# Projections of a retention layer from tokens split into two float32r parts, and per-image output products

## The chip, the cores and the metric

The kernel runs on one core of one Trainium2 chip. The metric is the device time of one execution in microseconds (us). Before the change three runs gave a median of 1262.3 us (1261.14 to 1263.84). Faster, the same or slower is told from such runs of both kernels.

## The reference

Four images of 64 channels and 64 x 64 pixels, with 32 text tokens each, are turned into 4 x 4128 tokens of width 64 and go through four residual layers on LayerNorm:

```python
h = concat([tok(x), txt(x_txt)], axis=1)          # (4, 4128, 64)
h = h + attn(layernorm(h))                        # tied attention over the 4 images
h = h + moe_gelu(layernorm(h))                    # 8 experts, top 2
h = h + retention(layernorm(h), W_Q, W_K, W_V)
h = h + moe_relu(layernorm(h))                    # 8 experts, top 2
```

The change is in the retention, which for a sequence `z` of one image is

```python
Q, K, V = xpos_rope(z @ W_Q), xpos_rope(z @ W_K, downscale=True), z @ W_V
ret = (Q @ K.T) * D            # D[n, m] = 0.96875 ** (n - m) for n >= m, else 0
out = ret @ V
```

## The kernel before

All tokens stay in one on-chip tile `hid`, 128 tokens on the partitions, 33 blocks along the sequence (`NT`), 4 images (`B`). Eleven groups (`NG`) of three blocks (`TG`) are worked on in turn; `steps` calls each engine's `step(g, par, ahead, far)`, where `ahead` is the next group and `far` the one after, so that the LayerNorm and the first products of later groups are made beside the current one. Each engine has its instructions in an order written by hand, and they wait for one another through counting semaphores (`S(name)`); an engine never goes round a waiting instruction.

The stages follow one another: embedding, attention (`gram_pe`, `attn_v`, ...), first experts (`mix1_*`), retention (`ret_*`), second experts (`mix2_*`). The retention processes the 33 blocks in order in chunks, with a running 64 x 64 state per image. For block k = 3g + t:

- `turn` (TensorE, L643) transposes the normalized tokens `zz` of the next group, three transposes for each pair of images; ScalarE's `evac_r` (L1114) copies them to `zt`, channels of two images on the partitions, 64 each.
- `project` (L658) multiplies `zt` by `wqk` (64 x 320: Q and K in two orders of columns, and V), in float32, an image on each half of the array's rows, into four PSUM banks.
- VectorE's `rope` multiplies by the rotary tables, rA (L1006) and rB (L1007); GpSimd adds them to `rot` (L1290); ScalarE's `values` (L1213) copies V to `val` after rB.
- `turn_qk` (L668) transposes `rot`, ScalarE's `turned` (L1217) copies it to `qkT`.
- `scores` (L678) makes Q K^T, VectorE's `mask` (L1012) writes `pmat`; `outputs` (L687, L689) adds state and score products; `key_values` (L696) makes the state's increment; VectorE's `add` (L1017) and `update` (L1029, L1035) bring them into `hid` and `state`.

`ln_norm` (L354) finishes the LayerNorm of the next group, in the step t=0 of the current one. On TensorE the order in a step is scores(t), outputs(t-1), key_values(t), turn (t = 0, 1), turn_qk(t+1), project(t+2).

Each float32 matmul appears as two records in the trace, a float32r matmul and a transpose as one.

## Time and profile before

| | us |
|---|---|
| median of 3 runs | 1262.3 |
| the profiled execution, own time | 1263.84 |
| its span in the profile | 1261.8 |
| TensorE busy (PE) | 1093.3 |
| weight loads busy (PEld) | 619.0 |
| VectorE (DVE) | 730.5 |
| ScalarE (ACT) | 423.5 |
| GpSimd (POOL) | 300.2 |

All durations below come from that one execution; its own time is 2.0 us above its span. The retention lies between 703 and 890 us of the span. Of the 40 equal slices of the page, those in the middle of it have a granted clock of TensorE of 0.9 of full speed or more, the one in which it begins 0.8 and the one in which it ends 0.5. A row of the timeline has the start, the length, the engine, the line of the kernel, the operation, output and inputs, the shapes, how many such instructions are merged (x4), and in brackets how long the engine had been idle and whose work ended that.

### The profile page before, as it was taken

How to read it: one execution, taken by the hardware profiler on the slowest of the kernel's cores; microseconds unless marked ns; L12 is line 12 of the kernel's file. 1: busy time of each engine (PE TensorE's matmuls, PEld its weight loads, DVE VectorE, ACT ScalarE, POOL GpSimd, SP SyncE). 2: the span in 40 equal slices, each digit the busy share in tenths (PEclk: the TensorE clock that was granted, in tenths of full speed). 3: DMA queues.
4: the chain of work that ended last, by engine and by line, in shares of the span. 5: the costliest groups of instructions: out<-in, count | busy, mean ns of one | idle time of the engine just before them, and what ended most of it. 6: DMA issues, size and time to landing. Idle time of an engine off the chain costs nothing.

```text
span 1261.8 us, 15655 instructions
## 1 busy us (share of the span) xinstructions
PE 1093.3 (87%) x5959; PEld 619.0 (49%) x5959; DVE 730.5 (58%) x1413; ACT 423.5 (34%) x629; POOL 300.2 (24%) x193
## 2 busy tenths in 40 slices
PE   2699745579999968998989799998699999999997
PEld 0234334457777733443433477776444444444443
DVE  1899566553444456565657588887344444444442
ACT  1010111123333333444444223332144444444443
POOL 1000087605444421000001244444211111111100
PEclk9799978889999978999999899999599999999998
DMA  8864030000000000000000000000000002000201
GB/s 180 194 151 87 13 66 1 0 3 1 1 1 1 1 25 1 1 1 1 1 1 1 13 26 26 26 26 1 1 1 1 1 2 50 1 1 1 51 1 35
DMA packets 34281, 31.38 MB, mean 25 GB/s; under 512 B 28896, under 2 KB 30560, under 8 KB 32416
## 3 DMA queue, kind: packets, MB, share of 16 engines
q1 hardware_dynamic: 33712, 29.74, 10.6%
q8 instruction: 48, 0.79, 0.3%
q10 hardware_dynamic: 432, 0.59, 0.1%
q14 instruction: 25, 0.20, 0.1%
q0 software_dynamic: 64, 0.07, 0.0%
HBM read 25.53 MB, written 4.82 MB: 24 GB/s over the span
## 4 chain that ended last, share of the span: by engine, by line
PE 65%; DVE 19%; POOL 8%; issue 3%; ACT 3%; DMA 1%; ACTq 0%; SPq 0%; DVEq 0%; POOLq 0%
PE ps L563 11%; PE ps L572 10%; PE ps L297 8%; PE ps L1453 7%; PE ps L503 3%; PE ps L484 3%; PE ps L555 3%; PE ps L308 3%; PE ps L442 3%; DVE hc L914 3%; PE ps L283 2%; POOL zs L1253 2%; POOL ln_rs L384 2%; POOL rot L1290 2%; PE ps L433 2%
## 5 line engine op out<-in xcount | busy, mean ns | idle before, releaser
L384 POOL TENSOR_TENSOR ln_rs<-ln_ve,nhalf 128x12 f32<-128x12 f32 x44 | 100.0, 2273 | 555.7 <-DVE ln_ve L347 342.8
L1185 ACT ACTIVATE hc<-ps 128x768 f32<-128x768 f32 x176 | 133.3, 808 | 168.1 <-PE ps L563 168.1
L958 DVE SCALAR_TENSOR_TENSOR zc<-ztm,ps 128x384 f32<-128x384 f32 x176 | 89.6, 550 | 153.3 <-PE ps L555 153.3
L563 PE MATMUL ps<-zc,gw1x 64*128 64x384 f32 x704 | 139.8, 516 | 0.0
L572 PE MATMUL ps<-hc,gw 128*64 128x384 f32 x704 | 132.8, 499 | 0.0
L914 DVE TENSOR_TENSOR hc<-hact,ps 128x768 f32<-128x768 f32 x88 | 83.9, 953 | 80.9 <-PE ps L494 65.5
L1152 ACT ACTIVATE hact<-ps,fb 128x768 f32<-128x768 f32 x88 | 79.2, 900 | 93.6 <-PE ps L484 93.5
L1453 PE MATMUL ps<-ring,ident 128*128 128x512 f32 x224 | 99.1, 603 | 5.5 <-DVE ring L1549 2.5
L792 DVE TENSOR_TENSOR zs<-sig,ps 128x768 f32<-128x768 f32 x44 | 42.0, 954 | 97.2 <-PE ps L297 97.2
L563 PEld LDWEIGHTS ps<-zc,gw1x 64*128 64x128 f32 x704 | 61.5, 189 | 46.0 <-issue 22.9
L484 PE MATMUL ps<-ztm,fw 64*128 64x384 f32 x352 | 78.3, 523 | 0.0
L503 PE MATMUL ps<-hc,fw 128*64 128x384 f32 x352 | 77.1, 519 | 0.0
L572 PEld LDWEIGHTS ps<-hc,gw 128*64 128x64 f32 x704 | 42.8, 136 | 67.9 <-issue 54.0
L1453 PEld LDWEIGHTS ps<-ring,ident 128*128 128x128 f32 x224 | 43.0, 193 | 61.1 <-issue 52.5
L1290 POOL TENSOR_TENSOR rot<-rA,rB 128x512 f32<-128x512 f32 x33 | 47.8, 1449 | 102.0 <-DVE rB L1007 102.0
L297 PE MATMUL ps<-ztH,wmH 128*128 128x384 f32 x176 | 64.9, 369 | 5.4 <-DVE wmL L784 5.4
L380 ACT ACTIVATE lnbuf<-lnbuf 128x768 f32<-128x768 f32 x44 | 37.1, 842 | 89.4 <-DVE lnbuf L340 74.5
L409 POOL TENSOR_TENSOR lnbuf<-hid,ln_mean 128x768 f32<-128x768 f32 x22 | 32.4, 1473 | 138.0 <-DVE ln_mean L397 138.0
L1549 DVE TENSOR_TENSOR ring<-rows,wdyn 128x2048 f32<-128x2048 f32 x28 | 62.6, 2284 | 1.2 <-PE ps L1453 1.1
L1092 ACT ACTIVATE sig<-ps,bgc 128x768 f32<-128x768 f32 x44 | 39.7, 902 | 62.7 <-PE ps L283 59.9
L297 PE MATMUL ps<-ztL,wmH 128*128 128x384 f32 x176 | 60.4, 343 | 0.0
L297 PE MATMUL ps<-ztH,wmL 128*128 128x384 f32 x176 | 60.2, 342 | 0.0
(206 smaller groups left out, 1832.7 us busy)
## 6 DMA issues: line engine op xcount, KB each, us to landing
rows<-in_x_rows_dram SPq DMA_DIRECT2D x24, 528.0 KB, 11.7
tabc<-in_tables_dram SPq DMA_DIRECT2D x11, 384.0 KB, 3.0
out_dram<-hid SPq DMA_DIRECT2D x8, 384.0 KB, 4.9
xch<-in_x_dram SPq DMA_DIRECT2D x2, 1024.0 KB, 10.5
lnbuf<-in_x_dram SPq DMA_DIRECT2D x2, 1024.0 KB, 21.8
wdyn<-dynamic_weights SPq DMA_DIRECT2D x8, 144.0 KB, 3.1
out_dram<-hid SPq DMA_DIRECT2D x4, 256.0 KB, 3.7
gw<-in_L_ffn_W_dram SPq DMA_DIRECT2D x3, 256.0 KB, 4.5
```

The costliest lines, as they stand in the source:

```text
L297: mm = pe.matmul(ps[:, 2 + 2 * (k % 2) + h, 0:TW], w[:, 2 * i + h, pair, P * mc:P * mc + P], z[:, g, pair, :], start=(n == 0), stop=(n == 5))
L384: p.tensor_tensor(ln_rs[:, par], ln_ve[:, par], nhalf[:, :], ALU.pow).then_inc(S(ph + "rs_ready"), 1)
L484: mm = pe.matmul(ps[:, 2 * (u % 2) + h, 0:TW], fw1[half[h], P * e:P * e + P], ztm[half[h], par, c, :], start=True, stop=True)
L503: mm = pe.matmul(ps[half[h], 6, 0:TW], fw2[:, e, :], hc[:, u % 4, h, :], start=False, stop=(e == 3), skip_group_check=True)
L563: mm = pe.matmul(ps[:, 2 * (u % 2) + h, 0:TW], gw1x[half[h], P * e:P * e + P], zc[half[h], u % 4, :], start=True, stop=True)
L572: mm = pe.matmul(ps[half[h], 6, 0:TW], gw2[:, e, :], hc[:, u % 4, h, :], start=False, stop=(e == 7), skip_group_check=True)
L914: v.tensor_tensor(hc[:, u % 4], hact[:, u % 4], ps[:, 4:6, 0:TW], ALU.mult).then_inc(S("mhc_ready"), 1)
L958: v.scalar_tensor_tensor(zc[:, u % 4, :], ztm[:, par, u // 8, :], 1.0, ps[:, 4 + u % 2, 0:TW], ALU.add, ALU.mult).then_inc(S("xzc_ready"), 1)
L1152: s.activation(hact[:, u % 4], ps[:, b:b + 2, 0:TW], ACT.Gelu, bias=fb1[:, e:e + 1]).then_inc(S("mh_act"), 1)
L1185: s.activation(hc[:, u % 4], ps[:, b:b + 2, 0:TW], ACT.Relu).then_inc(S("xh_act"), 1)
L1290: p.tensor_tensor(rot[:, t, :, :, :], rA[:, :, :, :], rB[:, :, :, :], ALU.add).then_inc(S("rot_ready"), 1)
L1453: mm = pe.matmul(ps[:, base + q, :], ident[:, :], ring[:, k % RING, 8 * q:8 * q + 8, :], start=(n == 0), stop=(n == NTERM - 1))
```

## The change

The normalized tokens are split into a float32r part and the float32r remainder (`zst`, the two side by side, 64 columns each): ScalarE writes the first (`split_s`), VectorE the second (`split_low`). Transposed (`turn`, now one image's block at a time, four to a set, three sets (`SETS`) a group, all in step t=1 and through PSUM bank 7), the two parts lie on the two halves of the partitions. `project` multiplies this stacked tile by `wqkH` and by `wqkL`, the split of `wqk` that GpSimd makes once, on all 128 rows, per image in two pieces of columns: 256 (Q and K) and 64 (V, to a bank of its own). `values` waits for the projection alone. `outputs` makes the state's product per image. The banks of `turn_qk`, `outputs` and `key_values` move; the waits that kept `zz` for the transposes go.

```diff
         wqk = sb("wqk", [P, NQ], F32)
+        wqkH = sb("wqkH", [P, NQ], F32R)
+        wqkL = sb("wqkL", [P, NQ], F32R)
...
-            zt = sb("zt", [P, 2, 2, TW], F32, deep)
+            zst = sb("zst", [P, 2, GT, 2, D], F32R, deep)
+            zt = sb("zt", [P, 2, GT * P], F32R, deep)
...
         def ln_norm(v, ph, g, par):
             v.wait_ge(S(ph + "rs_ready"), g + 1)
-            if ph == "r" and late(g, 2):
-                v.wait_ge(S("rtp_ready"), 2 * g - 2)
-            dst = four(zz[:, par]) if ph == "a" else zz[:, par].rearrange("p (t b d) -> p b t d", b=B, t=TG)
-            v.tensor_tensor(dst, four(cen[:, par]), bc(three(ln_rs[:, par]), D), ALU.mult).then_inc(S(ph + "z_ready"), 1)
+            v.tensor_tensor(four(zz[:, par]), four(cen[:, par]), bc(three(ln_rs[:, par]), D), ALU.mult).then_inc(S(ph + "z_ready"), 1)
...
+        def split_low(v, ph, g, par):
+            v.wait_ge(S(ph + "zh_ready"), g + 1)
+            v.tensor_tensor(zst[:, par, :, 1, :], zz[:, par].rearrange("p (j d) -> p j d", d=D), zst[:, par, :, 0, :].bitcast(F32),
+                            ALU.subtract).then_inc(S(ph + "zl_ready"), 1)
...
-            def turn(g, par, j):
-
-                k = TG * (g - 1) + j + 1
-                if j == 0:
-                    pe.wait_ge(S("rz_ready"), g + 1)
-                if g >= 1:
-                    pe.wait_ge(S("rope_read"), k + 1)
-                    pe.wait_ge(S("val_ready"), k + 1)
-                elif j == 1:
-                    pe.wait_ge(S("rzt_ready"), 1)
-                z = zz[:, par].rearrange("p (t c n) -> p t c n", t=TG, c=2)
-                for t in range(TG):
-                    mm = pe.transpose(ps[:, t, 320:320 + P], z[:, t, j, :], ident[:, :])
+            def turn(g, par, q):
+                if q == 0:
+                    pe.wait_ge(S("rzl_ready"), g + 1)
+                if late(g, 1) or q >= 1:
+                    pe.wait_ge(S("rzt_ready"), SETS * g + q)
+                for j in range(4):
+                    mm = pe.transpose(ps[:, 7, P * j:P * j + P], zst[:, par, 4 * q + j].rearrange("p s d -> p (s d)").bitcast(F32), ident[:, :])
                 mm.then_inc(S("rtp_ready"), 1)
             def project(g, par, t):
                 k = TG * g + t
-                if t == 2 and g + 1 < NG:
-                    pe.wait_ge(S("rzt_ready"), 2 * g + 3)
-                else:
-                    pe.wait_ge(S("rzt_ready"), 2 * g + 2)
+                pe.wait_ge(S("rzt_ready"), SETS * g + SETS)
                 if late(g, 1) or t >= 1:
                     pe.wait_ge(S("rope_read"), k)
                     pe.wait_ge(S("val_ready"), k)
-                for j in range(2):
-                    for h in range(2):
-                        mm = pe.matmul(ps[:, 2 * j + h, 0:NQ], zt[half[h], par, j, P * t:P * t + P], wqk[half[h], :], start=True, stop=True, skip_group_check=True)
+                for b in range(B):
+                    zb = zt[:, par, P * (TG * b + t):P * (TG * b + t) + P]
+                    for dst, c in ((ps[:, b // 2, 256 * (b % 2):256 * (b % 2) + 256], slice(0, 4 * D)), (ps[:, 2, D * b:D * b + D], slice(4 * D, NQ))):
+                        for n, w in enumerate((wqkH, wqkL)):
+                            mm = pe.matmul(dst, zb, w[:, c], start=(n == 0), stop=(n == 1), skip_group_check=True)
                 mm.then_inc(S("qkv_mm"), 1)
             def turn_qk(g, t):
...
-                        mm = pe.transpose(ps[:, 7, P * (2 * pair + n):P * (2 * pair + n) + P], rot[:, t, n, 2 * pair:2 * pair + 2, :].rearrange("p b d -> p (b d)"), ident[:, :])
+                        mm = pe.transpose(ps[:, 4, P * (2 * pair + n):P * (2 * pair + n) + P], rot[:, t, n, 2 * pair:2 * pair + 2, :].rearrange("p b d -> p (b d)"), ident[:, :])
...
-                for j in range(2):
-                    pe.matmul(ps[:, 4, P * j:P * j + P], qkT[:, t, 2 * j, :], state[:, t, 2 * j:2 * j + 2, :], start=True, stop=False, skip_group_check=True)
-                    for b in (2 * j, 2 * j + 1):
-                        mm = pe.matmul(ps[:, 4, D * b:D * b + D], pmat[:, t, b, :], val[:, t, b, :], start=False, stop=True, skip_group_check=True)
+                for b in range(B):
+                    pe.matmul(ps[:, 3, D * b:D * b + D], qkT[:, t, 2 * (b // 2), :], state[:, t, b, :], start=True, stop=False,
+                              skip_group_check=True)
+                    mm = pe.matmul(ps[:, 3, D * b:D * b + D], pmat[:, t, b, :], val[:, t, b, :], start=False, stop=True,
+                                   skip_group_check=True)
                 mm.then_inc(S("ret_mm"), 1)
...
                 for t in range(TG):
+                    up = t == 1 and ahead is not None
+                    if up:
+                        turn(ahead, 1 - par, 0)
                     scores(g, t)
+                    if up:
+                        turn(ahead, 1 - par, 1)
                     if late(g, 1) or t >= 1:
                         outputs(TG * g + t - 1, (t - 1) % TG)
+                    if up:
+                        turn(ahead, 1 - par, 2)
                     key_values(g, t)
-                    if t < 2 and ahead is not None:
-                        turn(ahead, 1 - par, t)
                     if t < TG - 1 or ahead is not None:
...
             pe.wait_ge(S("state_zero"), 1)
-            for j in range(2):
-                turn(0, 0, j)
+            for q in range(SETS):
+                turn(0, 0, q)
...
+            link(p.tensor_copy(wqkH[:, :], wqk[:, :]))
+            p.tensor_tensor(wqkL[:, :], wqk[:, :], wqkH[:, :].bitcast(F32), ALU.subtract)
...
                         next(norms)
+                    if ahead is None and u >= 6:
+                        split_low(v, "r", u - 6, u - 6)
...
-                q4 = lambda c: ps[:, 0:4, c:c + 2 * D].rearrange("p b (n d) -> p b n d", n=2)
+                q4 = lambda c: ps[:, 0:2, :].rearrange("p a (c y) -> p (a c) y", c=2)[:, :, c:c + 2 * D].rearrange("p b (n d) -> p b n d", n=2)
...
+                    if t == 0 and late(g, 1) and ahead is not None:
+                        split_low(v, "r", ahead, 1 - par)
...
-        def evac_r(s, g, par, j):
-
-            s.wait_ge(S("rtp_ready"), 2 * g + j + 1)
-            s.activation(zt[:, par, j, :].rearrange("p (t n) -> p t n", t=TG), ps[:, 0:TG, 320:320 + P], ACT.Copy).then_inc(S("rzt_ready"), 1)
+        def split_s(s, ph, g, par):
+            s.wait_ge(S(ph + "z_ready"), g + 1)
+            if late(g, 2):
+                s.wait_ge(S(ph + "tp_ready"), SETS * (g - 1))
+            s.activation(zst[:, par, :, 0, :], zz[:, par].rearrange("p (j d) -> p j d", d=D), ACT.Copy).then_inc(S(ph + "zh_ready"), 1)
+
+        def evac_s(s, ph, g, par, banks):
+            for q in range(SETS):
+                s.wait_ge(S(ph + "tp_ready"), SETS * g + q + 1)
+                s.activation(zt[:, par, 512 * q:512 * q + 512], ps[:, banks[q % len(banks)], :], ACT.Copy).then_inc(S(ph + "zt_ready"), 1)
...
+                        if u >= 6:
+                            split_s(s, "r", u - 6, u - 6)
...
         def ret_s(s):
             def values(g, t):
-                s.wait_ge(S("rope_read"), TG * g + t + 1)
-                s.activation(val[:, t, :, :], ps[:, 0:4, 4 * D:NQ], ACT.Copy).then_inc(S("val_ready"), 1)
+                s.wait_ge(S("qkv_mm"), TG * g + t + 1)
+                s.activation(val[:, t, :, :], ps[:, 2, 0:4 * D].rearrange("p (b d) -> p b d", b=B), ACT.Copy).then_inc(S("val_ready"), 1)
             def turned(g, t):
                 s.wait_ge(S("qkT_mm"), TG * g + t + 1)
-                s.activation(qkT[:, t, :, :], ps[:, 7, :].rearrange("p (n q) -> p n q", n=4), ACT.Copy).then_inc(S("qkT_ready"), 1)
+                s.activation(qkT[:, t, :, :], ps[:, 4, :].rearrange("p (n q) -> p n q", n=4), ACT.Copy).then_inc(S("qkT_ready"), 1)
             def step(g, par, ahead, far):
                 for t in range(TG):
-                    if t < 2 and ahead is not None:
-                        evac_r(s, ahead, 1 - par, t)
+                    if t == 0 and late(g, 1) and ahead is not None:
+                        split_s(s, "r", ahead, 1 - par)
+                    if t == 1 and ahead is not None:
+                        evac_s(s, "r", ahead, 1 - par, (7,))
                     if t < TG - 1 or ahead is not None:
                         turned(g if t < TG - 1 else ahead, (t + 1) % TG)
...
-            for j in range(2):
-                evac_r(s, 0, 0, j)
...
                     if ahead is None and t == 1:
-                        p.wait_ge(S("rz_ready"), NG)
+                        p.wait_ge(S("rzl_ready"), NG)
...
             rope(0, 0)
             steps(p, step)
-            p.wait_ge(S("rtp_ready"), 2 * NG)
```

`key_values`, `add` and `update` differ in the bank alone (3 for 4).

## Rows read from the trace of the kernel before

**Rows 1.** The page, part 1: busy us, share, instructions (x), by engine.

```profile
PE 1093.3 (87%) x5959; PEld 619.0 (49%) x5959; DVE 730.5 (58%) x1413; ACT 423.5 (34%) x629; POOL 300.2 (24%) x193
```

**Rows 2.** Windows, steady part of the retention: busy us by engine, granted clock.

```profile
722.40:863.10 140.70, 129.08 (x1031) 104.74 (x1029) 120.43 (x272) 42.32 (x83) 60.66 (x36) 1.00 0.08 25
```

**Rows 3.** Timeline, the stage's ends: start, us, engine, line, count, idle before.

```profile
703.54 0.55 PE L643 MATMUL ps<-ident,lnbuf 128*128 128x128 f32 x3 [1.57 <-DVE state L1061]
...
705.79 0.90 PE L658 MATMUL ps<-wqk,zt 64*128 64x320 f32 x2 [0.58 <-ACT zt L1114]
...
712.14 2.50 PE L658 MATMUL ps<-wqk,zt 64*128 64x320 f32 x8
...
722.76 1.35 PE L658 MATMUL ps<-wqk,zt 64*128 64x320 f32 x8
...
863.01 1.35 PE L658 MATMUL ps<-wqk,zt 64*128 64x320 f32 x8
```

**Rows 4.** Timeline of step t=1, TensorE from scores on, and rA.

```profile
797.07 0.71 PE L678 MATMUL ps<-qkT 64*128 64x128 f32 x8
...
797.29 0.69 DVE L1006 TENSOR_TENSOR rA<-ps,tabc 128x512 f32<-128x512 f32 x1 [1.25 <-PE ps L658]
...
797.72 0.49 PE L687 MATMUL ps<-state,qkT 128*128 128x128 f32 x2
...
799.11 0.66 PE L696 MATMUL ps<-val,rot 128*128 128x128 f32 x4
...
799.61 0.49 PE L643 MATMUL ps<-ident,lnbuf 128*128 128x128 f32 x3
...
799.99 0.66 PE L668 MATMUL ps<-ident,rot 128*128 128x128 f32 x4
...
800.69 0.60 ACT L1217 ACTIVATE qkT<-ps 128x512 f32<-128x512 f32 x1
```

**Rows 5.** Timeline, steps t=2 and t=0: rA to turn_qk.

```profile
802.58 0.69 DVE L1006 TENSOR_TENSOR rA<-ps,tabc 128x512 f32<-128x512 f32 x1
...
805.28 0.66 PE L668 MATMUL ps<-ident,rot 128*128 128x128 f32 x4 [0.62 <-POOL rot L1290]
805.87 1.35 PE L658 MATMUL ps<-wqk,zt 64*128 64x320 f32 x8
807.05 0.71 PE L678 MATMUL ps<-qkT 64*128 64x128 f32 x8
...
807.55 0.69 DVE L1006 TENSOR_TENSOR rA<-ps,tabc 128x512 f32<-128x512 f32 x1
...
808.76 0.95 DVE L354 TENSOR_TENSOR lnbuf<-lnbuf,ln_rs 128x768 f32<-128x768 f32 x1
...
808.92 1.92 POOL L1290 TENSOR_TENSOR rot<-rA,rB 128x512 f32<-128x512 f32 x1 [0.36 <-DVE rB L1007]
...
810.89 0.66 PE L668 MATMUL ps<-ident,rot 128*128 128x128 f32 x4 [0.58 <-POOL rot L1290]
```

**Rows 6.** Timeline and source line: matmuls and loads of L297 (float32r), loads of L442.

```profile
394.95 0.34 PE L297 MATMUL ps<-ztL,wmH 128*128 128x384 f32 x1
395.13 0.34 PE L297 MATMUL ps<-ztH,wmL 128*128 128x384 f32 x1
...
L297 PEld LDWEIGHTS ps<-ztL,wmH x176: 187/188/338, 267.1 to 444.1; 128*128 128x128 f32 x176
...
1008.09 1.41 PEld L442 LDWEIGHTS ps<-wrB,ztm 128*128 128x128 f32 x12 [0.55 <-issue]
```

**Rows 7.** Timeline, end of the first expert stage: last act, last weigh.

```profile
696.71 0.90 ACT L1152 ACTIVATE hact<-ps,fb 128x768 f32<-128x768 f32 x1 [0.53 <-PE ps L484]
...
698.30 0.95 DVE L914 TENSOR_TENSOR hc<-hact,ps 128x768 f32<-128x768 f32 x1 [0.88 <-PE ps L494]
```

**Rows 8.** Timeline of GpSimd: its first instruction after the preparation of weights.

```profile
296.77 1.47 POOL L409 TENSOR_TENSOR lnbuf<-hid,ln_mean 128x768 f32<-128x768 f32 x1 [0.83 <-DVE ln_mean L397]
```

**Rows 9.** Timeline: the weight loads of L442 at the lower clock.

```profile
892.79 2.63 PEld L442 LDWEIGHTS ps<-wrB,ztm 128*128 128x128 f32 x12 [0.98 <-ACT ztm L1122]
```

More of the change, by code:

```diff
@@ L695, in key_values @@
                 for pair in range(2):
-                    mm = pe.matmul(ps[:, 4, 256 + P * pair:256 + P * pair + P], rot[:, t, 1, 2 * pair:2 * pair + 2, :].rearrange("p b d -> p (b d)"), val[:, t, 2 * pair:2 * pair + 2, :],
+                    mm = pe.matmul(ps[:, 3, 256 + P * pair:256 + P * pair + P], rot[:, t, 1, 2 * pair:2 * pair + 2, :].rearrange("p b d -> p (b d)"), val[:, t, 2 * pair:2 * pair + 2, :],
                                    start=True, stop=True, skip_group_check=True)
@@ L1016, in add @@
                 dst = hid[:, :, bass.ds(k, 1) if not isinstance(k, int) else slice(k, k + 1), :].rearrange("p b t d -> p b (t d)")
-                v.tensor_tensor(dst, dst, ps[:, 4, 0:256].rearrange("p (b d) -> p b d", b=B), ALU.add).then_inc(S("ret_added"), 1)
+                v.tensor_tensor(dst, dst, ps[:, 3, 0:256].rearrange("p (b d) -> p b d", b=B), ALU.add).then_inc(S("ret_added"), 1)
             def update(g, t):
@@ L1027, in update @@
                     own = state[r, t, :, :].rearrange("p (j r) d -> p r j d", r=2)[:, h]
-                    kv = ps[r, 4, 256:512].rearrange("p (j c) -> p j c", j=2)[:, :, D * h:D * h + D]
+                    kv = ps[r, 3, 256:512].rearrange("p (j c) -> p j c", j=2)[:, :, D * h:D * h + D]
                     ins = v.tensor_tensor(stt[r, :, :], own, kv, ALU.add)
@@ L1232, in step @@
                         ln_scalar(s, "x", t, t)
-            for j in range(2):
-                evac_r(s, 0, 0, j)
+            evac_s(s, "r", 0, 0, (7,))
             values(0, 0)
```

## Prediction

> **What bounds the kernel now.** I read the page first: a single core, TensorE busiest with 1093.3 us [rows 1], and the lines that the change touches (L643 to L697, L1006 to L1035, L1114, L1213, L1217) all in one stage, the retention. The windows of its steady part show it at the full granted clock, with TensorE busy 129.1 of 140.7 us and VectorE 120.4 [rows 2]: two engines close to their limit, ScalarE at 42.3 and GpSimd at 60.7 with room. Then I read the timeline of one group of three time steps. The stage repeats exactly: `project(1, ., 0)` starts at 722.76 and `project(10, ., 0)` at 863.01, nine groups later [rows 3], so a group takes 15.58 us, about 5.2 a step.
>
> In the step t=1, TensorE goes from `scores` to the next `scores` without a real wait [rows 4]: scores 0.65 us (797.07 to 797.72), outputs 1.39 (to 799.11), key_values 0.50, one `turn` of three transposes 0.38, then turn_qk from 799.99 and project. The reader is to see there that TensorE itself is the step. In t=2 and t=0 it waits for a chain through other engines: rA starts at 802.58 and turn_qk at 805.28, 2.70 us later; in t=0 it is 807.55 to 810.89, 3.34, as GpSimd's `rot` takes 1.92 beside `ln_norm` [rows 5]. These waits are its slack. VectorE has one gap a group, the 1.25 us before rA, for `project` [rows 4].
>
> The last two I take from t=2: turn_qk 0.59 (805.28 to 805.87, some 0.17 of it the switch to half rows, the rest four transposes of 0.1), project 1.18 until the next scores at 807.05 [rows 5]. Without waits TensorE's work in a group is 3 x (0.65 + 1.39 + 0.50 + 0.59 + 1.18) + 2 x 0.38 = 13.7 us, so it waits 1.9 of 15.58.
>
> **The change, part by part.** What a matmul costs here is decided by its weight load. In L442 each matmul moves only 16 columns, and twelve loads of 128x128 take 1.41 us, 0.118 each, or 0.11 from start to start if the last is drawn 0.19 long like those of L297 [rows 6]. I take 0.11. The same fits outputs: 12 records a step, 1.39 us, whether 64 or 128 columns move. A float32 matmul is two records. A matmul in float32r is one, and 384 columns take 0.18 us from start to start (394.95 to 395.13) [rows 6]. For 256 columns in proportion that is 0.12, for 64 only 0.03, so the 64-column ones cost their load, 0.11. And a load is issued for every record, even where the stationary tile repeats, as in the embedding's sums by the identity: the page counts 5959 loads for 5959 matmuls [rows 1].
>
> - *project.* Before: 4 matmuls, 8 records, the two 64-row halves side by side. After: per image the stacked tile `zb` against wqkH and wqkL, 256 and 64 columns each, so 16 records on all rows, 8 x 0.12 + 8 x 0.11 = 1.84 us. Its 8 x 320 = 2560 columns alone would take 1.2 us at 0.18 / 384 a column, no less than the 1.18 of before: the cheaper type saves nothing, and the loads of the narrow ones come on top. +0.66 a step.
> - *outputs.* The state product goes from 2 matmuls of 128 columns to 4 of 64: 4 to 8 records, with the 8 of `pmat` 16. 16 x 0.11 = 1.76, with the switches inside the old 1.39 I take 1.78: +0.39 a step.
> - *turn.* Six transposes a group become twelve, in three sets of four: 12 x 0.38 / 3 = 1.52 for 0.76, all in t=1. Each set shares bank 7 and waits for the evacuation of the one before (like the 0.60 us of L1217, 512 columns [rows 4]); scores, then outputs, lie between them, and key_values and turn_qk, about 1.0, before project. I take these waits as covered; uncovered they are up to 0.2 + 0.3 a group.
> - *switch of row mode.* It moves from before project to before scores; I leave the 0.17 in the 0.59.
> - *split.* On ScalarE one copy of 768 a group, on VectorE one subtraction, which costs 0.95 like `ln_norm`, L354, as wide [rows 5]. It stands after `mask` in t=0. ScalarE can copy only after `ln_norm` (808.76 + 0.95), so the subtraction waits some 0.3 us: VectorE's t=0 grows by 1.25, the very size of its gap [rows 4]. Hidden as long as TensorE is the slower; queued behind it are add and update, whose state outputs needs a step later. If TensorE weren't slower it would cost 0.1 a group.
> - *values* starts on qkv_mm, not on rope_read: earlier by two VectorE instructions, on an idle engine, and nobody waited for it. Nothing.
> - *End of the expert stage.* ScalarE's split (0.90 like L1152, as wide) stands before the last `act`, which ended 697.61; weigh(7) started 698.30, held by TensorE's L494 [rows 7]. VectorE's split_low fits into its 0.88 wait, 0.95 needed: +0.1 in all. The second pair lies in the tail of that stage.
> - *GpSimd's wqkH and wqkL*, 320 wide, about 1.2 us (an estimate from L409, 1.47 for two operands of 768 wide: less than half of it each), before `deep_ready`. GpSimd then waited 0.83 for VectorE (L409) [rows 8]; the 0.4 left lands on a LayerNorm due a chunk later. Nothing.
>
> **Sum for a group.** t=1: 0.65 + 1.78 + 0.50 + 0.59 + 1.84 + 1.52 = 6.88. t=2: the same without turns, 5.36; rot is due 2.70 after rA, that is about 2.8 after scores starts, and TensorE arrives after 0.65 + 1.78 + 0.50 = 2.93, so no wait. t=0: rot due at 3.44, wait 0.5: 5.87. Together 18.1 us against 15.58: +2.5, nine times: +22.7.
>
> Beginning of the stage: before, two turns took 703.54 to 705.79 [rows 3]. After, three, each 0.66 of transposes and about 0.65 of evacuation: 3.9 us, +1.7. The first two projects run at the lower clock (the same twelve loads of L442 take 2.63 there, 0.22 each [rows 9]): 16 x 0.22 = 3.5 for 2.5, +1.0 before the second starts. From the second, 712.14, to 722.76 it was 10.62; after 3.5 + 0.1 + 2.7 + 0.6 + 6.9 = 13.8, +3.1. Together +5.8. End of the stage, after 863.01: two more full-clock steps at +0.65 each, and the last two outputs at the low clock, 4 x 0.22 each: 1.3 + 1.8 = +3.1. With 0.1 from the expert stage: 22.7 + 5.8 + 3.1 + 0.1 = **+31.7 us**. The profiled execution took 1263.84 (span 1261.8), the median is 1262.3; 1.5 between them. Forecast 1295.
>
> **Rivals.**
> 1. *Light loads.* If a float32r load were far shorter than 0.11, project would be 8 x 0.12 + 8 x 0.05 = 1.36, a group 18.1 - 1.44 = 16.7 (above VectorE's 15.7 to 15.9). +1.1 x 9, +3.4 at the start (turns 1.7, the rest 1.7), +2.2 at the end: **1278**. For it: no row has a narrow float32r matmul, so 0.11 is taken over from float32. Against: the float32r loads of L297 are drawn 188 ns long [rows 6], and 0.19 is also what fits L442's float32 loads into 1.41.
>    The Trainium skill says the same as this rival: in "TensorE: Matmul & The Clock Gate", section "Weight-path perf modes", fast weight load switches on for 128 weights of a type other than FP32. By that rule the sum would be the 1278 above if float32r counts as such a type; by the rows it is 1295. The same section says that FP32 wins nothing, and which side float32r is on no row here shows.
> 2. *Level: VectorE sets the pace.* If records cost only their columns, project would be 2560 columns at 0.18 / 384, 1.2 us, or less, and outputs 1.5. Below about 1.05 us for project TensorE's group falls to 15.1 and VectorE's chain decides: 15.58 + 0.1. Then +0.9 in the groups and +1.7 for the turns, less 0.6 for the slow projects: **1265**, and level by measure. It needs loads to be free, which the 0.11 at 16 columns denies.
> 3. *Narrow float32r runs like float32.* If a product of 64 columns were as dear as two records, project is 8 x 0.12 + 16 x 0.11 = 2.7, +0.88 in 33 steps, more at the low clock: **1326**. For it: float32r is seen here at 384 columns alone. Against: only its load and columns are left to charge.
>
> **How the numbers follow.** Forecast 0.68; rival 1 0.15; rival 2 0.06; rival 3 0.11. Own range of the forecast: project 1.75 to 2.1, outputs +0.3 to +0.45, evacuation waits 0 to 0.5 and the rot wait 0.2 to 0.7 a group give 17.4 to 19.2 a group: 1288 to 1307. With rival 1 included the range is 1276 to 1308. Within 0.2% of before, 2.5 us, is what can't be told from no change: of rival 2 most lies there. Faster 0.03, same 0.05, slower 0.92.
>
> **What would show it.** project's 16 records a step taking 1.8 to 1.9 us; L687 with 264 records; groups 18 us apart by the starts of L337; VectorE's wait for L658 before all three rA; TensorE busy nearly all of the stage. Wrong if L658's narrow records start 0.05 us apart (rival 1) or 0.2 (rival 3), or if `turn` waits for ScalarE on the critical chain.

## The result, and the profile after

The changed kernel takes 1294.74 us (median of 4 runs, 1294.22 to 1299.94) against 1262.06 (4 runs, 1261.14 to 1263.84): ratio 1.0267, 95% interval 1.0243 to 1.0291. It is 32.7 us slower. The profiled execution took 1294.45 us, its span 1292.7.

In the page of the changed kernel TensorE has 462 records more than in [rows 1], and 41 us more of busy time (1093.3 before):

```profile
PE 1134.4 (88%) x6421; PEld 683.1 (53%) x6421; DVE 742.2 (57%) x1424; ACT 441.4 (34%) x651; POOL 301.6 (23%) x195
```

The windows of nine groups, from one `project(1, ., 0)` to `project(10, ., 0)` as in [rows 2] (columns: busy us of TensorE, its loads, VectorE, ScalarE, GpSimd; granted clock; DMA share; GB/s):

```profile
730.93:892.20 161.27, 158.23 (x1407) 149.98 (x1405) 128.59 (x276) 56.85 (x99) 60.72 (x36) 0.99 0.07 21
```

They are 161.27 us long where they were 140.70 (140.25 from row to row of [rows 3]), and TensorE is busy in 158.2 of them. VectorE has gone from 120.4 busy of 140.7 to 128.6 of 161.3: it now has slack, TensorE hardly any.

One steady group of the changed kernel, TensorE with VectorE's rA (L1014) and split_low (L370) between, answers to [rows 4, 5]. The lines are now: `project` L656, `turn` L642, `turn_qk` L666, `scores` L676, `outputs` L685 and L687, `key_values` L695.

```profile
760.21 1.04 DVE L370 TENSOR_TENSOR zst<-lnbuf,zst 128x768 fp32r<-128x768 f32 x1 [0.31 <-ACT zst L1125]
...
760.49 0.66 PE L666 MATMUL ps<-ident,rot 128*128 128x128 f32 x4 [0.30 <-POOL rot L1309]
...
760.90 0.36 PE L656 MATMUL ps<-wqkH,zt 128*128 128x256 f32 x1
...
761.11 0.28 PE L656 MATMUL ps<-wqkL,zt 128*128 128x256 f32 x1
...
761.22 0.19 PE L656 MATMUL ps<-wqkH,zt 128*128 128x64 f32 x1
...
761.25 0.28 PE L656 MATMUL ps<-wqkL,zt 128*128 128x64 f32 x1
...
761.36 0.36 PE L656 MATMUL ps<-wqkH,zt 128*128 128x256 f32 x1
...
762.74 0.66 PE L642 MATMUL ps<-ident,zst 128*128 128x128 f32 x4
...
762.95 0.69 DVE L1014 TENSOR_TENSOR rA<-ps,tabc 128x512 f32<-128x512 f32 x1 [0.38 <-PE ps L656]
...
763.33 0.72 PE L676 MATMUL ps<-qkT 64*128 64x128 f32 x8
764.09 0.66 PE L642 MATMUL ps<-ident,zst 128*128 128x128 f32 x4
...
766.31 0.61 PE L642 MATMUL ps<-ident,zst 128*128 128x128 f32 x4
...
767.60 0.39 PE L656 MATMUL ps<-wqkH,zt 128*128 128x256 f32 x1
...
769.72 0.69 DVE L1014 TENSOR_TENSOR rA<-ps,tabc 128x512 f32<-128x512 f32 x1 [0.92 <-issue]
...
770.21 0.43 PE L685 MATMUL ps<-state,qkT 128*128 128x64 f32 x2
...
772.04 0.66 PE L695 MATMUL ps<-val,rot 128*128 128x128 f32 x4
...
772.90 0.36 PE L656 MATMUL ps<-wqkH,zt 128*128 128x256 f32 x1
```

The four records of an image start at 760.90, 761.11, 761.22 and 761.25, and the next image at 761.36: 0.46 us for four, 0.115 a record, and 1.84 from 760.90 to 762.74. `project` starts at 760.90, 767.60 and 772.90 and, in the next group, at 778.70: steps t=1, t=2 and t=0 of 6.70, 5.30 and 5.80 us, 17.80 a group against 15.58. In t=2 TensorE no longer waits for `rot`, where [rows 5] had 0.62, and in t=0 only 0.30 where they had 0.58. VectorE's rA, which waited for `project` once a group [rows 4], does so in all three steps, here 0.38 and 0.92 (the second is put down to issue, but it begins where `project` ends).

The beginning of the stage, TensorE's timeline, answers to [rows 3] (three turn sets, then the first three `project`):

```profile
699.06 1.04 PE L642 MATMUL ps<-ident,zst 128*128 128x128 f32 x4 [1.57 <-DVE state L1071]
700.79 1.11 PE L642 MATMUL ps<-ident,zst 128*128 128x128 f32 x4 [0.69 <-ACT zt L1130]
702.59 1.12 PE L642 MATMUL ps<-ident,zst 128*128 128x128 f32 x4 [0.69 <-ACT zt L1130]
704.39 0.58 PE L656 MATMUL ps<-wqkH,zt 128*128 128x256 f32 x1 [0.69 <-ACT zt L1130]
...
711.58 0.56 PE L656 MATMUL ps<-wqkH,zt 128*128 128x256 f32 x1
...
718.67 0.56 PE L656 MATMUL ps<-wqkH,zt 128*128 128x256 f32 x1
```

And the granted clock (the column after GpSimd's busy time) in windows of 1 us, at its fall and its return, first the changed kernel's, then that of the kernel before:

```profile
699.00:700.00 1.00, 0.94 (x4) 0.64 (x4) 0.01 (x1) 0.00 (x0) 0.00 (x0) 0.59 0.00 0
...
733.00:734.00 1.00, 1.00 (x10) 0.96 (x9) 0.00 (x0) 0.00 (x0) 0.00 (x0) 0.84 0.00 0
```

```profile
705.00:706.00 1.00, 0.42 (x4) 0.21 (x4) 0.00 (x0) 0.49 (x1) 0.00 (x0) 0.64 0.00 0
...
715.00:716.00 1.00, 1.00 (x10) 0.79 (x7) 1.00 (x3) 0.00 (x0) 0.00 (x0) 0.74 0.00 0
```

After the change TensorE is at 1.2 GHz (0.50) from about 699.2 to 733.3, 34 us; before it was from about 705.3 to 715.5, 10 us. A turn set takes 1.04 to 1.12 there and 0.66 in the steady group. From the clearing of the state to the last outputs the stage takes 224.2 us (698.3 to 922.5) and took 186.9 (702.8 to 889.7):

| us | before | after | difference | forecast |
|---|---|---|---|---|
| clearing of the state to `project(1, ., 0)` | 20.0 | 32.6 | +12.6 | +5.8 |
| nine groups | 140.25 | 161.27 | +21.0 | +22.7 |
| the rest, to the last outputs | 26.7 | 30.3 | +3.6 | +3.1 |
| stage | 186.9 | 224.2 | +37.3 | +31.6 |

The stage has grown by 37.3 us and the profiled executions differ by 30.6. The rest, 1263.84 - 186.9 = 1076.9 before and 1294.45 - 224.2 = 1070.2 after, is scatter: the same sum gives 1070.2 to 1076.6 in the profiled executions of the twelve kernels below (1070.4 in that of the kernel before, profiled once more).

### The profile page after: what moved, and what is told of

It reads as the page before. It is cut to its first block, busy times and chain, and to the rows that moved or that the text cites. A ratio compares the mean times of both kernels' runs of the same rounds, so it can differ in the third digit from the quotient of the medians.

```text
span 1292.7 us, 16603 instructions
## 1 busy us (share of the span) xinstructions
PE 1134.4 (88%) x6421; PEld 683.1 (53%) x6421; DVE 742.2 (57%) x1424; ACT 441.4 (34%) x651; POOL 301.6 (23%) x195
## 4 chain that ended last, share of the span: by engine, by line
PE 73%; DVE 12%; POOL 7%; issue 3%; ACT 2%; DMA 1%; ACTq 0%; SPq 0%; DVEq 0%; POOLq 0%
PE ps L568 10%; PE ps L577 10%; PE ps L300 8%; PE ps L1471 6%; PE ps L656 5%; PE ps L508 3%; PE ps L489 3%; PE ps L560 3%; PE ps L311 3%; PE ps L447 3%; DVE hc L920 3%; PE ps L286 2%; POOL zs L1272 2%; POOL ln_rs L389 2%; PE ps L685 2%
## 5 line engine op out<-in xcount | busy, mean ns | idle before, releaser
L656 PE MATMUL ps<-wqkH,zt 128*128 128x256 f32 (+1 forms) x264 | 67.8, 294 | 0.7 <-ACT zt L1130 0.7
```

What stands on the lines that cost most here:

```text
L656: mm = pe.matmul(dst, zb, w[:, c], start=(n == 0), stop=(n == 1), skip_group_check=True)
```

## The experiments

All were run beside the kernel before. In this table the parts of the stage are as above and come from the one profiled execution of each kernel; the time is the median of its runs. "After" is the changed kernel.

| kernel | time (range) | ratio, 95% interval | beginning | nine groups | rest | step t=1, t=2, t=0 |
|---|---|---|---|---|---|---|
| before | 1262.06 (1261.14 to 1263.84) | | 20.0 | 140.3 | 26.7 | 4.79, 5.19, 5.61 |
| after | 1294.74 (1294.22 to 1299.94) | 1.0243 to 1.0291 | 32.6 | 161.3 | 30.3 | 6.70, 5.30, 5.80 |
| e_out | 1285.33 (1282.99 to 1289.06) | 1.0162 to 1.0218 | 30.1 | 155.5 | 27.4 | 6.25, 5.23, 5.80 |
| e_narrow | 1300.9 (1290.69 to 1325.71) | 1.0233 to 1.0391 | 29.3 | 158.8 | 30.2 | 6.65, 5.24, 5.75 |
| e_f32 | 1315.88 (1312.55 to 1318.51) | 1.0411 to 1.0457 | 28.3 | 181.5 | 32.6 | 7.41, 6.16, 6.61 |
| e_split | 1294.56 (1292.62 to 1297.15) | 1.0253 to 1.0289 | 32.7 | 161.3 | 30.3 | 6.70, 5.30, 5.80 |
| e_banks | 1291.0 (1289.9 to 1293.68) | 1.0222 to 1.0254 | 27.9 | 160.2 | 30.3 | 6.70, 5.30, 5.80 |
| e_vals | 1314.55 (1311.14 to 1318.53) | 1.0408 to 1.0464 | 32.9 | 175.4 | 30.6 | 7.80 (9.05), 5.30, 5.80 |
| e_joined | 1295.71 (1293.43 to 1296.62) | 1.0247 to 1.0287 | 24.7 | 169.8 | 29.1 | 7.94 (8.86), 4.68, 5.55 |
| e_joined2 | 1277.84 (1274.03 to 1280.1) | 1.0102 to 1.0146 | 23.6 | 150.8 | 29.1 | 6.53, 4.69, 5.54 |
| e_all | 1281.98 (1281.1 to 1283.67) | 1.0154 to 1.0185 | 20.9 | 159.5 | 27.9 | 7.51, 4.61, 5.61 |
| e_spread | 1260.57 (1258.96 to 1262.53) | 0.999 to 1.001 | 18.6 | 141.4 | 27.9 | 4.81, 5.63, 5.28 |
| e_spread_only | 1288.57 (1286.16 to 1291.02) | 1.0202 to 1.0243 | 29.9 | 155.0 | 31.0 | 5.66, 5.67, 5.80 |

The kernel before was run again beside them; its medians in the four sets of runs were 1261.67, 1261.47, 1260.31 and 1261.6 us, and the ratios are to those.

**The kernel before, profiled once more (c_before).**

> The kernel before once more, for its trace alone. The retention grew by 37 us from the one trace to the other (from VectorE's clearing of the state to the last outputs: 698.3 to 922.7 after, 702.8 to 889.9 before), the whole span by 31; the stages outside lost 6 us that no edit touches. If these 6 are scatter from one execution to the next, this trace begins the retention anywhere between 698 and 703 us and its other stages differ from the first trace by several us too. If they come from the change, it agrees with the first trace: the retention begins at 702.8 within 0.5 and lasts 187.1.

1257.76 us in this run. The group is 15.58 us again and the stage 187.4 us (698.1 to 885.5). Here the clock fell with the first turns, which begin at 698.89 (0.56 in the window from 699 to 700), and it was back by 713. So where the clock falls at the end of the expert stage varies from execution to execution; that it comes back only 34 us later belongs to the change.

**The outputs as before (e_out).** The state's product goes back to two matmuls of 128 columns, 12 records a step for 16.

```diff
-                for b in range(B):
-                    pe.matmul(ps[:, 3, D * b:D * b + D], qkT[:, t, 2 * (b // 2), :], state[:, t, b, :], ...)
+                for j in range(2):
+                    pe.matmul(ps[:, 3, P * j:P * j + P], qkT[:, t, 2 * j, :], state[:, t, 2 * j:2 * j + 2, :], ...)
```

> The changed kernel with outputs put back to two state products of 128 columns: 12 records a step for 16. Theory (a load of 0.11 us for each record decides, and waits hide part): outputs 1.83 to 1.39 us; in t=1 all of it is won, in t=2 0.14 until rot is due, in t=0 nothing, so 0.58 a group and 2 at the ends, -7 us, about 1288. Rival (the work simply adds up): -0.44 in 33 steps, -14.5, about 1280. Rival (outputs cost their columns, which are the same): no change.

TensorE's timeline, step t=2 of this kernel:

```profile
766.55 0.49 PE L685 MATMUL ps<-state,qkT 128*128 128x128 f32 x2
...
767.94 0.55 PE L694 MATMUL ps<-val,rot 128*128 128x128 f32 x3
```

1.39 us for the outputs (766.55 to 767.94), as before the change, against 1.83 in after (770.21 to 772.04). But only t=1 gives it all back (-0.45). In t=2 it is 0.07 and in t=0 nothing: there TensorE now waits for `rot` instead. The time fell by 9.4 us, in the trace 5.8 in the nine groups, 2.5 in the beginning and 2.9 in the rest.

**Narrow products (e_narrow).** The 256 columns of Q and K are cut to 64; the records stay sixteen.

```diff
-                    for dst, c in ((ps[:, b // 2, 256 * (b % 2):256 * (b % 2) + 256], slice(0, 4 * D)), ...
+                    for dst, c in ((ps[:, b // 2, 256 * (b % 2):256 * (b % 2) + D], slice(0, D)), ...
```

> The changed kernel with the 256-column products of project cut to 64 columns: it leaves out three quarters of Q and K. 16 records as before, 1024 columns for 2560. Theory (loads decide): project stays at 16 x 0.11, 1.75 to 1.85 us for 1.84, -3 to 0 us. Rival (columns decide, or float32r loads are light): project 0.5 to 0.9 us, the group falls to where VectorE sets it, 15.9 for 17.8, -17 us or more, about 1277.

```profile
765.07 0.28 PE L656 MATMUL ps<-wqkL,zt 128*128 128x64 f32 x1
765.18 0.28 PE L656 MATMUL ps<-wqkH,zt 128*128 128x64 f32 x1
765.30 0.28 PE L656 MATMUL ps<-wqkL,zt 128*128 128x64 f32 x1
```

Records of 64 columns start 0.11 us apart, and the sixteen take 1.79 us for 1.84: with 16 x 64 = 1024 columns left of 2560, all that is gained is 0.05 us a step. What `project` pays for is its sixteen weight loads. TensorE's loads in after say the same:

```profile
760.99 0.19 PEld L656 LDWEIGHTS ps<-wqkL,zt 128*128 128x128 f32 x1
761.11 0.19 PEld L656 LDWEIGHTS ps<-wqkH,zt 128*128 128x128 f32 x1
761.23 0.19 PEld L656 LDWEIGHTS ps<-wqkL,zt 128*128 128x128 f32 x1
```

They start 0.12 us apart, whether the product is wide or narrow, while the two narrow products between them start only 0.03 apart (761.22 and 761.25): it is the load, and not a floor under each product, that costs 0.11. The runs of this kernel scatter by 35 us. The two longest, 1309.22 and 1325.71, had a mean granted clock of 0.922 and 0.910, the two others 0.937 and 0.938; why isn't shown, so I rest nothing on the median; the steps of its profile are what counts.

**The products in float32 (e_f32).** The stacked tile is multiplied by the unsplit `wqk` in float32: 8 matmuls of two records, 256 and 64 columns as in after.

```diff
-                        for n, w in enumerate((wqkH, wqkL)):
-                            mm = pe.matmul(dst, zb, w[:, c], start=(n == 0), stop=(n == 1), ...)
+                        mm = pe.matmul(dst, zb.bitcast(F32), wqk[:, c], start=True, stop=True, ...)
```

> The changed kernel with project in float32 on the same stacked tile, one product by wqk where there were two by its parts: again 16 records, all rows. Theory (a float32 record of 256 columns costs two passes, 0.23 us, one of 64 its load, 0.11): project 2.7 for 1.84, +0.9 in 33 steps, +29 us, about 1323. Rival (the loads cover the columns in either type): no change.

```profile
761.94 2.73 PE L655 MATMUL ps<-wqk,zt 128*128 128x256 f32 x16
764.50 0.61 PE L642 MATMUL ps<-ident,zst 128*128 128x128 f32 x4
```

Again sixteen records, but 2.56 us (761.94 to 764.50). With the same number of loads a float32 record of 256 columns is dearer than one of float32r: (2.56 - 1.84) / 8 = 0.09 us more, if the narrow ones cost the same. So wide products do gain from the type, 0.72 us a step here, but the kernel before needed only eight records for 1.18 us. The time is 21 us above that of after, not the 29 expected: the group is 20.17.

**The subtraction (e_split).** From the third group on `split_low` subtracts one twelfth of its width.

```diff
+            w = slice(0, GT if ph == "r" and isinstance(g, int) and g < 2 else 1)
-            v.tensor_tensor(zst[:, par, :, 1, :], ...
+            v.tensor_tensor(zst[:, par, w, 1, :], ...
```

> The changed kernel with VectorE's split_low cut to one twelfth from the third group on: it leaves out the low parts of eleven of twelve blocks there. Theory (the subtraction lies beside a slower TensorE): no change, within 0.1%, though VectorE is 0.85 us less busy a group. Rival (VectorE sets t=0): -0.85 nine times, -7.5 us.

The steps are the same to 0.01 us and the time is 1294.56. VectorE's 1.04 us a group lie in its waits for TensorE.

**Three banks for the first turn sets (e_banks).**

```diff
-            def turn(g, par, q):
+            def turn(g, par, q, bank=7):
...
-                turn(0, 0, q)
+                turn(0, 0, q, (7, 5, 6)[q])
```

> The changed kernel with the first group's three sets of transposes in three PSUM banks (7, 5, 6), so that none waits for an evacuation at the stage's beginning. That beginning grew by 12.6 us (state cleared to second group's project: 20.0 before, 32.6 after), and 5.8 had been forecast. Theory (the rest is the lower clock, which lasts to 733 us instead of 714): sets back to back save 2 to 3 us, and if TensorE, less idle, gets its clock back sooner, up to 8 in all. Rival (the waits themselves are the excess and the clock stays as long): -2 alone.

TensorE's timeline at the start of the stage:

```profile
703.45 2.57 PE L642 MATMUL ps<-ident,zst 128*128 128x128 f32 x12 [1.57 <-DVE state L1071]
706.70 0.58 PE L656 MATMUL ps<-wqkH,zt 128*128 128x256 f32 x1 [0.69 <-ACT zt L1130]
```

The sets follow one another in 2.57 us, and `project` starts 3.25 after the first instead of 5.33 (699.06 to 704.39). The beginning is 4.7 us shorter, more than the 2.1 saved, and the full clock is back 25 us after the clearing of the state and not 35 (0.63 in the window from 724 to 729, 1.00 in the next). The median is 3.7 lower; the intervals of the two ratios overlap.

**`values` after rB again (e_vals).** The wait of the kernel before for ScalarE's copy of V:

```diff
-                s.wait_ge(S("qkv_mm"), TG * g + t + 1)
+                s.wait_ge(S("rope_read"), TG * g + t + 1)
```

> The kernel after with one wait changed: the ScalarE copy `values` waits for `rope_read` again (as before the change) and not for `qkv_mm`. Theory: the runs of the joined product showed that ScalarE takes its work in order, and that `values(g,2)` stands ahead of the copy of the first turn set. If `values` waits for rB, the copy of the first turn set starts later and TensorE's second turn set of step t=1 waits for it; the step t=1 goes from 6.70 us to about 8.1, the group from 17.80 to about 19.2, nine groups +13 us: about 1307 us. Rival, what the prediction said (the earlier `values` is worth nothing): steps 5.80, 6.70, 5.30 as in after, 1295 us.

ScalarE and TensorE in step t=1 of this kernel:

```profile
765.17 0.38 ACT L1231 ACTIVATE val<-ps 128x256 f32<-128x256 f32 x1 [2.48 <-DVE rB L1015]
765.45 0.59 ACT L1130 ACTIVATE zt<-ps 128x512 fp32r<-128x512 f32 x1
...
766.10 0.65 PE L642 MATMUL ps<-ident,zst 128*128 128x128 f32 x4 [1.14 <-ACT zt L1130]
```

ScalarE's copy of V stands in its queue ahead of the copy of the first turn set. It now ends only after rB, the second turn set shares bank 7 with the first and waits 1.14 us for that copy, and outputs and everything behind stand still. The time rose by 20 us, more than the 13 expected; in the trace the stage is 14.7 longer. Six of the nine groups have t=1 at 7.80, the last three at 9.05 to 9.08, because there the clock falls as well (below). The profiled execution is the shortest of the four, 1311.14; whether the longer ones, up to 1318.53, have more such groups isn't shown. The edit that the prediction put at nothing is what keeps this wait away.

**One product of 320 columns (e_joined).** Q, K and V of an image in one bank, eight records a step for sixteen, with the banks of the kernel before; `values` waits for rB again, and `turn` and `turn_qk`, which now share bank 7, wait for each other's copies.

```diff
-                    for dst, c in ((ps[:, b // 2, 256 * (b % 2):256 * (b % 2) + 256], slice(0, 4 * D)), (ps[:, 2, D * b:D * b + D], slice(4 * D, NQ))):
-                        for n, w in enumerate((wqkH, wqkL)):
-                            mm = pe.matmul(dst, zb, w[:, c], ...)
+                    for n, w in enumerate((wqkH, wqkL)):
+                        mm = pe.matmul(ps[:, b, 0:NQ], zb, w[:, :], ...)
...
-                s.wait_ge(S("qkv_mm"), TG * g + t + 1)
+                s.wait_ge(S("rope_read"), TG * g + t + 1)
```

> The changed kernel with Q, K and V of an image in one product of 320 columns, 8 records for 16, the same 2560 columns, all work done; the banks are those of before (project 0 to 3, outputs 4, turn_qk 7 together with turn, which adds a wait of 0.4 to 0.6 us in t=1). Theory (loads decide): project 1.84 to 1.2; t=0 and t=2 fall to VectorE's pace (about 5.4 and 5.0), t=1 by 0.1 to 0.2; -0.8 a group, -3 at the ends, -10 us, about 1285. Rival (columns decide): project 1.8, and the waits for bank 7 make it 0 to +5.

`project` takes 1.25 us, as I expected, but the time did not fall: 1295.71. Step t=1 has taken it all:

```profile
777.30 0.38 ACT L1236 ACTIVATE val<-ps 128x256 f32<-128x256 f32 x1 [2.15 <-DVE rB L1020]
777.58 0.59 ACT L1135 ACTIVATE zt<-ps 128x512 fp32r<-128x512 f32 x1
...
778.23 0.66 PE L644 MATMUL ps<-ident,zst 128*128 128x128 f32 x4 [1.44 <-ACT zt L1135]
```

It is the wait of e_vals, here 1.44 us. I found it first here and did not know whether ScalarE's order or the bank, which `turn_qk` now shares with the turn sets, was to blame. The next kernel moves one instruction.

**The copy ahead of `values` (e_joined2).**

```diff
-                        evac_s(s, "r", ahead, 1 - par, (7,))
+                        evac_s(s, "r", ahead, 1 - par, (7,), (1, 2))
...
+                    if t == 0 and ahead is not None:
+                        evac_s(s, "r", ahead, 1 - par, (7,), (0,))
```

> The joined product (Q, K and V of an image in one product of 320 columns, eight records), with one move more: on ScalarE the copy of the first turn set stands ahead of `values(g,2)`. Theory (ScalarE's order made the wait of 1.45 to 1.6 us ahead of the second turn set): the step t=1 falls from 7.93 to 8.86 us to about 6.6, the group from 18.9 to about 17, and the time by some 13 to 17 us against the joined product's 1295.7, to 1279 to 1283 us. Rival (the wait comes from the bank that the turn sets and `turn_qk` share): the step t=1 stays near 8 us and the time at 1295.

```profile
771.73 0.60 ACT L1135 ACTIVATE zt<-ps 128x512 fp32r<-128x512 f32 x1 [1.01 <-PE ps L644]
772.87 0.38 ACT L1236 ACTIVATE val<-ps 128x256 f32<-128x256 f32 x1 [0.54 <-DVE rB L1020]
...
772.38 0.65 PE L644 MATMUL ps<-ident,zst 128*128 128x128 f32 x4
```

Now the copy (771.73) stands ahead of V's (772.87) and TensorE's second set starts with it done. t=1 is 6.53, the time 1277.84, the ratio 1.0124 for 1.0267: some 18 us for the order of one copy. The bank was not to blame for that wait. Sharing it has a smaller price of its own, a wait of `turn_qk` in t=1:

```profile
775.99 0.63 PE L671 MATMUL ps<-ident,rot 128*128 128x128 f32 x4 [0.33 <-ACT zt L1135]
```

**Joined, outputs as before, three banks (e_all).** The edits of e_joined, e_out and e_banks together.

> The changed kernel with the joined 320-column products, outputs as before, and three banks for the first transposes. Theory: t=0 5.4, t=1 6.1, t=2 5.0, 16.5 a group for 17.8, -12 us, with the ends -19: about 1275, so still 1% above the kernel before. Rival (the split pays once its narrow records and the extra outputs are gone): level with the kernel before, 1262, or below.

1281.98, not the 1275 expected, which took e_joined for better than it was: the same wait stands in t=1 (7.51). Next to e_joined it is 13.7 us better, and the beginning, 20.9 us, is almost that of the kernel before.

**One turn set a step (e_spread).** e_all, and the norm written in the order step, image, width, so that set q holds the images of step q; the third set is turned in t=0 of its own group, and ScalarE copies one set a step.

```diff
-                    zb = zt[:, par, P * (TG * b + t):P * (TG * b + t) + P]
+                    zb = zt[:, par, P * (B * t + b):P * (B * t + b) + P]
...
                     scores(g, t)
+                    if t == 0 and late(g, 1):
+                        turn(g, par, 2)
+                    elif t and ahead is not None:
+                        turn(ahead, 1 - par, t - 1)
                     if late(g, 1) or t >= 1:
                         outputs(TG * g + t - 1, (t - 1) % TG)
```

> All of the change's doubled precision, its cost laid out anew: one product of 320 columns for each image, the outputs as before, the first group's three turn sets in three banks, the norm written in the order step, image, width (so that turn set q holds the four images of step q), and one turn set in each step instead of three in step t=1. Theory: TensorE's added work is then spread over three steps, which before had waits of 0.5 to 1.3 us each; steps about 5.5, 5.3, 5.0 us, the group 15.8, so nine groups cost 2 us more than before and the low clock at the beginning 3 to 5 us: 1263 to 1269 us. Rival (the total of TensorE's work bounds it wherever it stands, as the 160 of 163 us busy suggest): the group stays at 17 to 17.7 and the time at 1278 to 1282.

1260.57 us against 1260.31 for the kernel before: ratio 1.0, interval 0.999 to 1.001. That is the whole computation of the change, both parts of the tokens and both of the weights, at the time of the kernel before. The steps are 4.81, 5.63 and 5.28.

**Only that spreading (e_spread_only).** The same edit of the turn sets in the changed kernel, with its sixteen records of `project`, sixteen of outputs, and its banks. It tells apart whether the bunching of the sets or TensorE's total was the cost.

> The kernel after with the layout of its turn sets alone changed: the norm written in the order step, image, width, turn set q holding the four images of step q, and one turn set in each step instead of three in t=1. Products (sixteen records), outputs (sixteen records) and banks as in after. Theory (TensorE's issue is full in after): its steady group has 5.5 us of projections, 5.5 of outputs, 1.5 of turn sets and about 4.6 of scores, key products and turns of Q and K, 17.1 of the 17.8 us, so spreading can win no more than about 0.7 us in a group: 17.1 to 17.8, the time 1288 to 1295 us. Rival (the three turn sets in one step are what costs, since spreading them took 21 us off the joined kernel, 1282.0 to 1260.6): the group falls to about 15.8 and the time to about 1274.

1288.57: 6 us, not 21. Windows of 50 us in the steady part, first this kernel's, then e_spread's, then those of the kernel before:

```profile
760.00:810.00 50.00, 50.00 (x458) 48.25 (x457) 42.22 (x89) 18.56 (x33) 20.22 (x12) 1.00 0.09 25
```

```profile
760.00:810.00 50.00, 45.89 (x379) 41.15 (x380) 45.81 (x100) 19.22 (x35) 21.17 (x13) 1.00 0.08 25
```

```profile
760.00:810.00 50.00, 46.11 (x372) 37.66 (x369) 43.37 (x97) 14.36 (x28) 23.12 (x14) 1.00 0.08 25
```

With after's records, spread, TensorE is busy in all of the 50 us, and the group is 17.13 (the 155.0 us of the nine groups hold one slow step in the first). With fewer records (379 in the window for 458) it is busy in 45.9, VectorE in 45.8, and the group is 15.71 to the 15.58 of the kernel before. So there are two costs: the total of TensorE's records, which spreading did not hide, and on top of it the order.

The 21 us from e_all to e_spread are not the spreading alone. In e_all TensorE waits 1.45 us for ScalarE's copy in each of the nine groups, 13 us in all, and e_joined2 shows that this wait goes by moving one copy. How much the spreading would add to that kernel with outputs as before and three banks was not run.

## Why the prediction was right, and where it was not

The mechanism on record, TensorE held by its weight loads, is what the traces show, and the time lies close: 1295 forecast, 1294.74 measured. Term by term it was less good than that. The sum on record, 31.7 above a median of 1262.3, is in fact 1294.0; the forecast has it as 1295.

- **TensorE sets all three steps, by weight loads.** Right. `project` 1.84 forecast and measured; e_narrow shows that its columns hardly count, and rival 1 (light loads, 1278) falls with it, although the sign on record for it, narrow records starting 0.05 us apart, is met by one start in four (761.22 to 761.25): the sign should have asked for the mean, which is 0.115. The reason: a load of a float32r tile costs 0.11 us from start to start, as one of float32 [rows 6]. The Trainium skill ("TensorE: Matmul & The Clock Gate", section "Weight-path perf modes") has fast loads for 128 weights of a type other than FP32; the 0.11 us here say that float32r does not get them, or that they don't show in this kernel. Rival 2 (level at 1265) needed free loads and falls too. Rival 3 (narrow float32r as dear as two records) forecast `project` at 2.7 and has to give way to the 1.84; even the float32 of e_f32 takes 2.56.
- **The group**: 18.1 forecast, 17.80 measured (6.88, 5.36, 5.87 against 6.70, 5.30, 5.80). The small overestimate is mostly in t=1. The turn sets' own evacuation waits don't appear, as assumed. Outputs at 1.83 for 1.78: +0.44 a step where +0.39 was forecast.
- **The beginning was mis-sized**: +5.8 forecast, +12.6 measured. The prediction let only the first two projects run at the lower clock. The rows show it at 1.2 GHz until 733.3, so that from the second project to `project(1, ., 0)` it is 19.35 us (711.58 to 730.93) where the sum had 13.8, and the first three turn sets take 5.33 where it had 3.9. e_banks supports this: take the two waits out of the turns, and more comes back than they were long. Between the first two projects the sum held: 7.2 us (704.39 to 711.58), 0.8 more than before, for the 1.0 forecast.
- **The nine groups and the end**: +21.0 for +22.7, and +3.6 for +3.1. Of the 21.0, 1.1 is the lower clock again, in the first step t=2 (6.38 us for 5.30).
- **The sum**: the stage grew by 37.3 us in the traces, 5.7 more than forecast, and the time by 32.7. The two profiled executions differ by 6.7 outside the stage, in the other direction, and the other kernels' profiles lie between them there. So the 0.3 us between forecast and median are partly luck: the forecast was good to about 5 us.
- **"`values`: nothing" was wrong.** It is true that nobody waited for V. But its place in ScalarE's queue is ahead of the copy that TensorE's second turn set needs; with the old wait it would have cost 15 to 20 us (e_vals). The prediction's "evacuation waits covered" held only through the edit that it put at nothing.
- **split hidden**: right, shown by e_split. The wait of 0.31 us for ScalarE and the 1.04 us are there as forecast (0.3 and 0.95).
- **GpSimd's two instructions and the expert stage's 0.1** were not tested; no difference outside the stage stands out from the scatter of 6.7 us.

Why the clock comes back so late is left open, but the other profiles narrow it. After the clearing of the state it was back by 13 us before (715.5 - 702.8), 35 in after, 25 in e_banks and 12 in e_spread (712 - 700.5), with a spell at 1.00 in between; its beginning is the shortest of all, 18.6. The start of the clock's fall, which varies between executions of one kernel, doesn't explain it: in c_before it fell as early as in after. Nor do the waits of the first turn sets: e_f32 and e_joined have the same two waits of 0.69 us as after. The window from 719 to 723, first in after, then in e_f32:

```profile
719.00:723.00 4.00, 4.00 (x21) 3.80 (x19) 0.69 (x2) 0.98 (x2) 0.00 (x0) 0.50 0.00 0
```

```profile
719.00:723.00 4.00, 2.57 (x19) 2.28 (x18) 2.30 (x7) 0.60 (x1) 1.26 (x1) 1.00 0.00 0
```

The clock there is 0.50 in all seven kernels whose `project` makes sixteen float32r records (after, e_out, e_narrow, e_split, e_banks, e_vals, e_spread_only), and 1.00 in the other seven profiles (the kernel before twice, e_f32, e_joined, e_joined2, e_all, e_spread). So the long stretch goes with the form of the product that the change chose, though TensorE is busy in all 4.00 us of after's window; by what mechanism no run here shows.

## What to carry to other kernels

Count the records of each engine's step, not its arithmetic: a narrow matmul of 64 columns costs its weight load, so splitting one product by columns or by image doubles its records (`project` 1.84 us for 1.25). Q, K and V joined (8 records for 16), the outputs as before, three banks at the start and one turn set in each step together paid for the whole split. When an instruction is said to cost nothing because nobody waits for its result, look at who waits behind it in its queue: here that was worth 15 to 20 us. And a forecast that hits the total is checked term by term all the same, since two misses can cancel.

## What was not expected of the hardware

A short wait of TensorE can cost more than its length, and not always. In e_vals the step t=1 has the same wait in every group, 1.14 us. In six groups it takes 7.80 us, in the last three 9.05 to 9.08. Windows of the last of them (the clock after GpSimd's busy time):

```profile
901.00:903.00 2.00, 1.47 (x14) 1.47 (x14) 0.17 (x1) 1.07 (x2) 0.92 (x1) 1.00 0.00 0
904.00:906.00 2.00, 2.00 (x11) 2.00 (x10) 0.17 (x1) 0.60 (x1) 0.00 (x0) 0.50 0.03 8
907.00:909.00 2.00, 2.00 (x22) 1.96 (x21) 0.50 (x2) 0.28 (x1) 0.00 (x0) 0.99 0.00 0
```

The clock falls to 0.50 after the wait (900.4 to 901.5) and is back by 907, and the step takes 9.05 us. In e_joined, with 1.44 us of waiting, three of the last six groups have it, 8.86 for 7.94. In e_all, with 1.45 us of waiting in all nine groups, none has it (7.50 each). Why the same wait does it in one group and not in another no run here shows.
